# Column tiles of 32 for three recurrent gate products, and another first stretch and last output, in an LSTM and GRU kernel

## The edit

The recurrent products of i, f and g are cut into four column strips of 32 instead of two of 64; o and all other products stay at 64. In the last slot, the last step's output no longer goes through TensorE: VectorE adds up its three parts, transposes them in blocks of 32x32, and a DMA of its own writes that step, while the three steps before it go out through a transposing product of 96 columns, a copy on ScalarE and a DMA of ScalarE's queue. In the first stretch, a group of zero products moves ahead of the product for cond, the first x product of o moves behind the recurrent products of i, f and g, and a product that opens a bank moves behind those of v. GpSimd no longer computes ident_neg.

```
             def mm(out_, lhsT, rhs, strip=STRIP):
-                for c in range(0, P, STRIP):
+                for c in range(0, P, strip):
+                    last = nc.tensor.matmul(out_[c:c + strip], lhsT[:, c:c + strip], rhs, start=False, stop=False,
...
             def recurrent(t, g):
                 return mm(gate_cols(t // TG, g)[:, t % TG, :],
-                          Wh_g2[:, :] if g == 3 else Wh_sb[:, g * P:(g + 1) * P], H[:, hc:hc + N])
+                          Wh_g2[:, :] if g == 3 else Wh_sb[:, g * P:(g + 1) * P], H[:, hc:hc + N],
+                          STRIP if g == O else STRIP // 2)
...
-            keep_busy(z_ps[1], 2)
-            keep_busy(z_ps[1], 1)
+            keep_busy(z_ps[1], 3)
             pe.wait_ge(x0_in, 16)
             pe.wait_ge(ident_ready, 1)
             mm_first(x0T_ps[:, 0:P], x0_rows[:, :], ident[:, :]).then_inc(xT_ready, 1)
-            keep_busy(z_ps[1], 1)
+            keep_busy(z_ps[1], 1).then_inc(opened, 1)
             pe.wait_ge(cond_in, 16)
             mm_first(cond_ps[:, 0:N], cond_rows[:, :], ident[0:N, 0:N]).then_inc(condT_ps_ready, 1)
-            keep_busy(z_ps[1], 1).then_inc(opened, 1)
...
-            for g in range(NG):
+            for g in IFG:
                 x_steps(g, 0, 2)
-            open_bank(z_ps[0], 2 * N)
...
                     last.then_inc(lstm_pre, 1)
+                    x_steps(O, 0, 2)
                     mm(gate_cols(0, O)[:, 0, :], Wh_sb[:, O * P:(O + 1) * P], condT2[:, :]).then_inc(o_pre, 1)
...
# VectorE, the end
             run_slots(slot)
-            y_out(Q - 1)
+            dve.wait_ge(pz_ready, T)
+            dve.wait_ge(y_rest_ready, 1)
+            stt(y_last[:, :], Pz[:, (T - 1) % 2, :], 0.5, y_rest[:, :], ALU.mult, ALU.add).then_inc(y_last_ready, 1)
+            dve.wait_ge(y_last_ready, 1)
+            nc.vector.transpose(y_last_rows[:, :], y_last[:, :]).then_inc(y_last_rows_ready, 1)
...
# ScalarE, slot T
+                    act.wait_ge(yT_ready, Q)
+                    act.wait_ge(out_done[1], 16 * (Q // 2 - 1))
+                    nc.scalar.mul(y_rows[0:LATE, 1, :], y_ps[0:LATE, 0:P], 0.5).then_inc(y_late_copied, 1)
+                    act.wait_ge(y_late_copied, 1)
+                    act.dma_start(out_groups[Q - 1][0:TG - 1], y_rows[0:LATE, 1, :]).then_inc(out_late, 16)
...
# TensorE, the end
             run_slots(slot)
-            pe.wait_ge(pz_ready, T)
-            y_part(P // 2, Pz[:, :, :].rearrange("p t n -> p (t n)"), ident[:, :]).then_inc(yT_ready, 1)
```

More of the change, by code:

```diff
@@ L43, in lstm_then_gru_residual @@
     out_groups = out.rearrange("b (q t) d -> q t b d", t=TG)
+    out_last = out[:, T - 1, :].rearrange("b (j c) -> j b c", c=N)
+    LATE = (TG - 1) * N
     ctx = ExitStack()
@@ L57, in lstm_then_gru_residual @@
         ident = sb("ident", [P, P])
-        ident_neg = sb("ident_neg", [P, P])
         x0_rows = sb("x0_rows", [P, D])
@@ L98, in lstm_then_gru_residual @@
         y_rows = sb("y_rows", [P, 2, D])
+        X1_half = sb("X1_half", [P, N])
+        y_rest = sb("y_rest", [P, N])
+        y_last = sb("y_last", [P, N])
+        y_last_rows = sb("y_last_rows", [P, N])
         warm = sb("warm", [P, 1])
@@ L130, in lstm_then_gru_residual @@
         ident_ready = sem("ident_ready")
-        ident_neg_ready = sem("ident_neg_ready")
         warm_zero = sem("warm_zero")
@@ L178, in lstm_then_gru_residual @@
         y_rows_ready = sem("y_rows_ready")
+        x1_halved = sem("x1_halved")
+        y_rest_ready = sem("y_rest_ready")
+        y_last_ready = sem("y_last_ready")
+        y_last_rows_ready = sem("y_last_rows_ready")
+        y_late_copied = sem("y_late_copied")
+        out_late = sem("out_late")
         out_done = [sem("out_done0"), sem("out_done1")]
@@ L236, in lstm_then_gru_residual @@
         X2_FIRST_USE = {2: 1, 3: 3, 4: 2, 5: 4, 6: 2, 7: 4}
-        Y_X1 = {12: 0, 13: 1, 16: 2, 17: 3, 20: 4, 24: 5, 28: 6, 32: 7}
-        Y_G = {12: 0, 13: 1, 16: 2, 17: 3, 21: 4, 25: 5, 29: 6}
+        Y_X1 = {12: 0, 13: 1, 16: 2, 17: 3, 20: 4, 24: 5, 28: 6, 31: 7}
+        Y_G = {12: 0, 13: 1, 16: 2, 17: 3, 21: 4, 25: 5, 29: 6, 32: 7}
         def run_slots(slot):
@@ L258, in _ @@
             sp.dma_start(x_rows[:, :], x_blocks).then_inc(x_in, 16)
-            for q in range(Q):
+            for q in range(Q - 1):
                 sp.wait_ge(y_rows_ready, q + 1)
                 sp.dma_start(out_groups[q], y_rows[:, q % 2, :]).then_inc(out_done[q % 2], 16)
+            sp.wait_ge(y_last_rows_ready, 1)
+            sp.dma_start(out_last, y_last_rows[:, :]).then_inc(out_late, 16)
             sp.wait_ge(out_done[0], 16 * Q // 2)
-            sp.wait_ge(out_done[1], 16 * Q // 2)
+            sp.wait_ge(out_done[1], 16 * (Q // 2 - 1))
+            sp.wait_ge(out_late, 32)
         @block.gpsimd
@@ L295, in slot @@
                                             H[:, hc:hc + N], ALU.add).then_inc(x1_ready, 1)
-                if t == T - 2:
-                    nc.gpsimd.tensor_scalar(ident_neg[:, :], ident[:, :], -0.5, None,
-                                            ALU.mult).then_inc(ident_neg_ready, 1)
             run_slots(slot)
@@ L404, in slot @@
                     nc.scalar.activation(hh[:, g % 2, :], hh_cols(g), ACT.Tanh, scale=0.5).then_inc(hh_ready, 1)
+                if t == T:
+                    act.wait_ge(yT_ready, Q)
[3 more added lines that the diff above has]
+                    act.dma_start(out_groups[Q - 1][0:TG - 1], y_rows[0:LATE, 1, :]).then_inc(out_late, 16)
                 if t == 1:
@@ L474, in slot @@
                         ALU.mult, ALU.add).then_inc(c_ready, 1)
+                if t == T:
+                    dve.wait_ge(x1_ready, T)
+                    c = (T - 1) % (4 * TG) * N
+                    nc.vector.tensor_scalar(X1_half[:, :], X1[:, c:c + N], 0.5, None, ALU.mult).then_inc(x1_halved, 1)
                 if g >= 1:
@@ L498, in slot @@
                     x2_copy(*X2_COPIES[t])
-                if t in Y_G:
+                if t in Y_G and Y_G[t] < Q - 1:
                     y_out(Y_G[t])
+                if t == T:
+                    dve.wait_ge(an_ready, T)
+                    dve.wait_ge(x1_halved, 1)
+                    stt(y_rest[:, :], An[:, gb_, :], -0.25, X1_half[:, :], ALU.mult, ALU.add).then_inc(y_rest_ready, 1)
                 if g == 0:
@@ L522, in _, with mm @@
             run_slots(slot)
-            y_out(Q - 1)
+            dve.wait_ge(pz_ready, T)
[3 more added lines that the diff above has]
+            nc.vector.transpose(y_last_rows[:, :], y_last[:, :]).then_inc(y_last_rows_ready, 1)
         @block.tensor
         def _(pe):
-            def mm(out_, lhsT, rhs):
-                for c in range(0, P, STRIP):
-                    last = nc.tensor.matmul(out_[c:c + STRIP], lhsT[:, c:c + STRIP], rhs, start=False, stop=False,
+            def mm(out_, lhsT, rhs, strip=STRIP):
+                for c in range(0, P, strip):
+                    last = nc.tensor.matmul(out_[c:c + strip], lhsT[:, c:c + strip], rhs, start=False, stop=False,
                                             skip_group_check=True)
@@ L633, in slot @@
                     last.then_inc(v_ps_ready, 1)
+                    open_bank(z_ps[0], 2 * N)
                     pe.wait_ge(gates_ready, 1)
@@ L731, in slot @@
                     fill(t, 2)
[L732 to L737, removed]
             def y_x1(q):
@@ L742, in y_x1, with y_product @@
                     pe.wait_ge(y_rows_ready, q)
-                mm_first(y_ps[:, 0:P], X1[:, q % 4 * TG * N:(q % 4 + 1) * TG * N], ident[:, :], stop=False).then_inc(yx_done, 1)
+                c = q % 4 * TG * N
+                w = TG * N if q < Q - 1 else LATE
+                y_product(w, X1[:, c:c + w], True).then_inc(yx_done, 1)
             def y_g(q):
                 gc = q % 4 * TG * N
[L747 to L753, removed]
+                w = TG * N if q < Q - 1 else LATE
+                pe.wait_ge(g_ready, min(TG * q + TG, T - 1) + 1)
+                y_product(w, G[:, gc:gc + w], False).then_inc(yT_ready, 1)
+            def y_product(w, part, first):
+                for c in range(0, w, STRIP):
+                    e = min(c + STRIP, w)
+                    last = nc.tensor.matmul(y_ps[c:e, 0:P], part[:, c:e], ident[:, :], start=first, stop=False,
+                                            skip_group_check=True)
+                return last
             run_slots(slot)
-            pe.wait_ge(pz_ready, T)
-            y_part(P // 2, Pz[:, :, :].rearrange("p t n -> p (t n)"), ident[:, :]).then_inc(yT_ready, 1)
 _INS = ['x', 'cond_1024', 'L0_cond_Wx', 'L0_cond_Wh', 'L0_cond_b',
```

## The computation

```
x: (32, 32, 128)   cond: (32, 128)
# LSTM, h0 = cond, c0 = 0; for each step t:
a = x_t @ Wx + b + h @ Wh                 # i, f, o, g: 4 x 128 columns
c = sigmoid(f) * c + sigmoid(i) * tanh(g)
h = sigmoid(o) * tanh(c)
x = x + hs
# GRU, h = 0, v* = cond @ C* + b*; for each step t:
z = sigmoid(x_t @ W_z + h @ U_z + vz)
r = sigmoid(x_t @ W_r + h @ U_r + vr)
hh = tanh(x_t @ W + (r * h) @ U + vh)
h = (1 - z) * h + z * hh
out = x + hs
```

## The kernel as it stood

| what | value |
|---|---|
| median of 3 runs | 74.29 us (73.97 to 74.51) |
| profiled execution | 73.61 us |
| its span, first to last instruction | 71.6 us |
| mean granted TensorE clock | 0.988 |
| busy: TensorE matmul / weight load / VectorE / ScalarE | 65.6 / 57.3 / 49.0 / 43.7 us |
| chain that ended last | TensorE 86%, VectorE 4%, ScalarE 3% |
| matmul records, and weight loads, each | 1656 |

### Profiler output for the unedited kernel

The page is one execution under the profiler, slowest core; times in us unless marked ns, Lnnn a source line. Parts: engine busy times, 40 slices in busy tenths (PEclk is TensorE's granted clock), DMA queues, the critical chain, the costliest instruction groups (busy, mean ns, idle before and its releaser), DMA issues.

```text
span 71.6 us, 4069 instructions
## 1 busy us (share of the span) xinstructions
PE 65.6 (92%) x1656; PEld 57.3 (80%) x1656; DVE 49.0 (68%) x279; ACT 43.7 (61%) x251; POOL 13.6 (19%) x47
## 2 busy tenths in 40 slices
PE   4999898999999999999999999999999999988910
PEld 2439787987998899999999899889988998875600
DVE  1151677777887788788777877787778777876310
ACT  0715666676776777677667666776677766664300
POOL 4895111111111111111111111111111111411000
PEclk9999999999999999999999999999999999999995
DMA  0685760000000000001100110001000100010001
GB/s 0 132 289 163 166 258 0 9 0 9 9 0 0 9 0 0 9 4 44 34 9 0 41 46 0 0 14 37 9 0 0 46 0 9 5 37 9 0 0 37
DMA packets 3626, 2.57 MB, mean 36 GB/s; under 512 B 872, under 2 KB 3208, under 8 KB 3608
## 3 DMA queue, kind: packets, MB, share of 16 engines
q1 hardware_dynamic: 2904, 2.23, 10.3%
q10 hardware_dynamic: 576, 0.02, 0.5%
q0 software_dynamic: 128, 0.07, 0.4%
HBM read 1.79 MB, written 0.52 MB: 32 GB/s over the span
## 4 chain that ended last, share of the span: by engine, by line
PE 86%; DVE 4%; ACT 3%; issue 2%
PE hr_ps L531 29%; PE lstm_ps L531 26%; PE z_ps L531 8%; PE o_ps L531 7%; PE z_ps L538 3%; PE y_ps L538 3%; PE y_ps L531 2%; PE y_ps L546 2%; PE lstm_ps L538 1%; ACT tr L370 1%; DVE RH L419 1%; PE hr_ps L538 1%; ACT gates L353 1%; ACT th L374 1%; DVE vu L419 1%
## 5 line engine op out<-in xcount | busy, mean ns | idle before, releaser
L294 POOL TENSOR_TENSOR X<-X,H 128x32 f32<-128x32 f32 x32 | 8.0, 252 | 50.8 <-DVE H L419 50.8
L531 PE MATMUL lstm_ps<-H,Wh_sb 128*64 128x32 f32 x248 | 13.1, 227 | 0.4 <-DVE H L419 0.4
L531 PE MATMUL hr_ps<-X,gW 128*64 128x32 f32 x252 | 12.8, 222 | 0.0
L353 ACT ACTIVATE gates<-lstm_ps 128x96 f32<-128x96 f32 x32 | 8.0, 250 | 5.0 <-PE lstm_ps L531 3.1
L370 ACT ACTIVATE tr<-hr_ps 128x32 f32<-128x32 f32 x31 | 6.1, 197 | 8.0 <-PE hr_ps L531 7.9
L531 PE MATMUL hr_ps<-RH,gU_half 128*64 128x32 f32 x124 | 9.5, 231 | 1.3 <-DVE RH L419 1.0
L531 PEld LDWEIGHTS lstm_ps<-H,Wh_sb 128*64 128x64 f32 x248 | 9.8, 136 | 0.9 <-issue 0.5
L531 PEld LDWEIGHTS hr_ps<-RH,gU_half 128*64 128x64 f32 x124 | 6.1, 134 | 5.4 <-DVE RH L419 4.3
L404 ACT ACTIVATE hh<-hr_ps 128x32 f32<-128x32 f32 x32 | 6.3, 197 | 6.6 <-PE hr_ps L531 5.3
L531 PEld LDWEIGHTS hr_ps<-X,gW 128*64 128x64 f32 x252 | 10.1, 138 | 0.0
L419 DVE SCALAR_TENSOR_TENSOR Pz<-tz,hh 128x32 f32<-128x32 f32 x32 | 6.1, 192 | 5.6 <-ACT hh L404 4.9
(11 more groups left out here) (99 smaller groups left out, 144.7 us busy)
## 6 DMA issues: line engine op xcount, KB each, us to landing
x_rows<-in_x_dram SPq DMA_DIRECT2D x1, 512.0 KB, 3.8
out_dram<-y_rows SPq DMA_DIRECT2D x8, 64.0 KB
Wx_sb<-in_L_cond_Wx_dram SPq DMA_DIRECT2D x1, 256.0 KB, 3.6
Wh_sb<-in_L_cond_Wh_dram SPq DMA_DIRECT2D x1, 256.0 KB, 3.8
x_rows<-in_x_dram SPq DMA_DIRECT2D x2, 64.0 KB
gC<-in_L_cond_C_r_dram SPq DMA_DIRECT2D x1, 64.0 KB, 3.2
gC<-in_L_cond_C_z_dram SPq DMA_DIRECT2D x1, 64.0 KB, 2.8
gC<-in_L_cond_C_dram SPq DMA_DIRECT2D x1, 64.0 KB, 3.0
```

The lines of the kernel that those rows point to most:

```text
L294: nc.gpsimd.tensor_tensor(X1[:, c:c + N], X2[:, g * N:(g + 1) * N], H[:, hc:hc + N], ALU.add).then_inc(x1_ready, 1)
L353: nc.scalar.activation(gates[:, t % 2, 0:L], lstm_ps[t // TG % 2][:, t % TG * L:(t % TG + 1) * L], ACT.Tanh, scale=0.25).then_inc(gates_re ...
L531: last = nc.tensor.matmul(out_[c:c + STRIP], lhsT[:, c:c + STRIP], rhs, start=False, stop=False, skip_group_check=True)
```

## Forecast, written ahead of the run

The recurrent slots were taken as bound by one serial circle (H, i/f/g products on TensorE, gates, vu, cell, th), the GRU circle about as long. 74.29 less 0.6 of gains plus 4.0 for the strips gave 77.7 us, range 73.7 to 85.0.

## Measured

The kernel now needs 1.4% more time.

The changed kernel takes 74.9 us (median of 10 runs, 74.42 to 76.72) against 74.12 us for the kernel before (10 runs): ratio 1.0138, 95% interval 1.0101 to 1.0176. It is slower by 1.4%, or some 1.0 us. The ratio leaves out two slow runs of the changed kernel, of 76.05 and 76.72 us. The profiled execution took 74.65 us, with a span of 72.4 us, 0.8 us more than before.

What follows compares the result with a forecast made beforehand.

Steps and rivals of the forecast that it cites:

- The price of a size change: TensorE changes column tile size twice per recurrent slot; each change was priced at 0.10 us.
- the prediction's transpose: A 128-wide transpose on TensorE, started 0.22 us after the 64-wide product before it, as if that had to finish first.
- The records: i, f and g products: 24 narrow records take the same 0.37 us as 12, likelier than 0.37 us more per slot.
- the forecast slot: Recurrent slot from i/f/g to i/f/g: 1.97 us instead of 1.84, 0.13 us more.
- What the strips cost in all: Narrow strips in the recurrent slots: 0.13 us more per slot, over 31 slots 4.0 us.
- The one-time gains: 0.4 us saved at the end by two VectorE operations, some 0.2 us at the start by moved products.
- The direction: Whole kernel: slower by over 1%, chance 0.77; within 1% 0.10; faster by over 1% 0.13.
- The other end of the forecast: Whole kernel: tile size changes cost nothing and narrow loads half, so only the gains remain: 73.6 us.
- A second circle: The GRU circle in the recurrent slots, through TensorE's queue, about as long as the serial circle through H and the gates.

## Afterwards

### Why the prediction was wrong in size

- **The main cause.** The narrow strips made the kernel 1.4% slower. Put alone into the kernel before, they gave 74.92 us against 73.53 (ratio 1.0152); with the strips back at 64 and the rest of the change kept, the kernel took 73.84 us against 73.53, no measurable difference. They cost time in two ways. In every steady slot the two changes of column tile size (64 to 32 ahead of i, f and g, and back ahead of o) cost a little more than the narrow records save: 1.865 us instead of 1.845, some 0.5 us in all. The rest stands in the first slots, and a part of it is a stop of TensorE at the end of its first packet of instructions: 0.16 us in the changed kernel's profile, 0.64 us with the strips alone, none with the strips back.
- **The price of a size change (held).** It was put at 0.10 us from a transpose that came late. With all strips at 32 the distance from i/f/g to o fell from 0.33 to 0.21 us, and in the changed kernel the change to narrow adds 0.12 us at the step from RH to i/f/g (0.10 ahead of the first narrow record, 0.02 in the first round); so a change costs 0.12 to 0.13 us. With f alone back at 64, two more changes per slot made the slot 2.17 us and the kernel 83.28 us. The Trainium skill, TensorEngine Tiling, Key Properties, says that changing the tiling mode drains TensorE. The trace agrees in that the next product waits; that the array is empty by then can't be read from it, as RH's product is recorded until 41.98 us, with a modelled end, and i/f/g start at 41.91. The same holds for the prediction's transpose, which started at 16.88 us while the product before it is recorded until 16.95.
- **The records (the step that failed).** The prediction weighed the same 0.37 us for 24 narrow records as for 12 wide ones against a fixed price per record, and took the first. Both were too dear: the records started 9 ns apart on average (16 of them in 0.15 us) instead of 31, so that three products need 0.21 us, 0.16 less. The 31 ns were no price of a record: the strips of a round start 7 ns apart, and a round takes 58 ns at 64 columns and 32 ns at 32, whether it has two strips or four. The Trainium skill, TensorEngine Tiling, Key Properties, lets different tiles load weights and multiply in parallel; the starts 7 ns apart agree. With 0.21 us the forecast slot, 0.22 us from RH to i/f/g, 0.37 + 0.10 to o and 1.28 to RH, or 1.97 us, becomes 1.81 us; measured were 0.23, 0.33 and 1.30, or 1.86.
- **What the strips cost in all.** Not 4.0 us but about 0.9: in the profiled executions the changed kernel's i/f/g trail those with the strips back by 0.40 us in the fourth recurrent slot (13.76 against 13.36) and by 0.92 us in the last (64.25 against 63.33). So 0.5 us lie in the steady slots, 0.02 each, and 0.4 us in the first four. Of these, 0.16 are the stop inside one product of o. Some 0.2 go with a later start of the GRU, where VectorE waited 0.32 us for a weight matrix to land and used it at 9.96 us instead of 9.54; why it landed later isn't shown.
- **The one-time gains (did not show).** 0.6 us were counted for the first stretch and the end. With the strips back these parts alone gave no gain (ratio 1.0028). Its first stretch was 0.39 us ahead of the kernel before (i/f/g at 7.82 instead of 8.21 us), and the last output left 0.35 us sooner after Pz. Against this, the 96-column output products delayed RH's product by 0.21 us in each of the last two slots, and the last DMA's issue lay 3.0 us before the span's end, where it had been 2.8. From the last i/f/g to the span's end passed 8.2 us with the strips back, against 7.9 before.
- **The direction.** Slower was right, and 74.9 us lay within the range, but 3.4 us were forecast and 1.0 came: the records' saving, left out, had nearly the size of the cost. The stop at the first packet of instructions, which adds to the loss, was in no term. The other end of the forecast, with the gains only, is 73.7 us by its own terms (74.29 - 0.6), not 73.6.

### What to carry to other kernels

Smaller column tiles make small float32 products start closer together (0.07 us instead of 0.12 for one product here), but a lone group of them among wider ones pays a wait of over 0.1 us at each end; so the size changes in the loop are to be counted before the records. A slot gets shorter where the change falls into time in which the engine waits for an operand anyway (1.74 us instead of 1.86 with RH narrow too), but more records can cost more than that in stops named "issue". A second circle of the same length, here the GRU's, takes back what the first one gains: in the first slot, which has no RH product yet, the strips alone gave 1.73 us instead of 1.85.

### What the runs showed that had not been expected

- A round of narrow strips (four records, 7 ns apart) took 32 ns, a round of wide ones (two records, 7 ns apart) 58 ns.
- With 3292 matmul records and as many weight loads TensorE stood still 30.5 us, in stops 126 to 128 matmul records apart, each ending 1.2 to 1.6 us after a packet of its instructions had landed; the packets landed 3.7 us apart on average. With 2148 records there were waits of 1.4 us by the profile's list, and with 2028, the strips alone, one of 0.6 us. The changed kernel, with 2024, is at the edge: it works through 127 records in an estimated 3.8 us (62 per slot of 1.86 us), and its list names no such wait, but the 0.16 us inside one product of o lie at the same matmul record, 218, as the 0.6 us. The instruction queue carried 25, 17, 16 and 16 packets of about 16 KB (0.41 MB in 25). The Trainium skill, Runtime: NRT & Kernel Launch, Instruction fetch mechanics, has instructions fetched in blocks of 16 KiB at a cost that is mostly hidden; the size agrees, the hiding failed where the strips were narrow everywhere.
- In the run with all strips at 32, the granted clock was 0.859 on average, with stretches at the lower level (1.2 GHz), after TensorE had stood still again and again; it stood still as often between 36 and 82 us, where the clock was full. The other profiled executions were at 0.98 to 1.0.
